# Pairs instead of eights: the layout of the one-hots behind the edge counts of a four-layer graph network

### Which function is being tuned?

```python
h = x @ W_pre + b_pre
loop_mask = (src != dst).astype(h.dtype)[:, None]
for l in range(3):
    msgs = h[src] * loop_mask
    agg = segment_sum(msgs, dst, num_segments=6250)
    x_neigh = agg @ W_conv[l] + b_conv[l]
    h = relu(concatenate([x_neigh, h], axis=-1) @ W_upd[l] + b_upd[l])
```

### Which lines change?

The one-hot tile keeps its 1024 elements and gets another order: four plates of 256, one after the other, each holding two columns side by side, so that element (plate x, lane l, column e) lies at place 256 x + 2 l + e. The operands of L1912 are then read with a stride of two elements, 4 bytes. `lane8` becomes `lane2`, each lane number written twice, read four times over. The comparison has four plates: for each plate two numbers, 4 bytes, are read again for each of the 128 lanes. The last group loses its short form and writes all 1024 elements too; its unused columns are filled with -1 ahead of time, by a memset that is moved to the front of `Windows` and now also covers the last group (704 elements where it was 312), with one semaphore count and one wait fewer behind it.

```diff
@@ Windows.on_vector
                 with dve.If(is_in_order(dve) == 1):
+                    link(dve.memset(late_bf[:, (GRPS - 1) * 2 * LATE:], -1.0))
                     dve.wait_ge(self.got, 16 * WINDOWS)
...
-                    dve.memset(near_numbers(slice(0, GRPS)), -1.0).then_inc(self.taken, 1)
-                    dve.wait_ge(self.taken, taken[0] + 1)
@@ Windows.on_tensor
-                            pe.wait_ge(self.taken, GRPS + n)
+                            pe.wait_ge(self.taken, GRPS + n - 1)
@@
-        lane8 = slab_b[:, BLKS * P:BLKS * P + SPAN * P].bitcast(BF16).rearrange("p (l e) -> p l e", e=8)
+        lane2 = slab_b[:, BLKS * P:BLKS * P + P].bitcast(BF16).rearrange("p (l e) -> p l e", e=2)
@@ first_state
-                        dve.tensor_copy(lane8, lane_bf[:].unsqueeze(2).to_broadcast([P, P, 8]))
+                        dve.tensor_copy(lane2, lane_bf[:].unsqueeze(2).to_broadcast([P, P, 2]))
@@ block_sums
-            hot = [a[:, :].bitcast(BF16).rearrange("p (l e) -> p l e", e=8) for a in spare]
+            hot = [a[:, :].bitcast(BF16).rearrange("p (x l e) -> p x l e", x=4, e=2) for a in spare]
+            lanes = lane2.unsqueeze(1).to_broadcast([P, 4, P, 2])
@@ block_sums, DVE
-                                if g < GRPS - 1:
-                                    dve.tensor_tensor(hot[t % 3], lane8, numbers.unsqueeze(1).to_broadcast([P, P, 8]),
-                                                      ALU.is_equal).then_inc(hot_ready, 1)
-                                else:
-                                    dve.tensor_tensor(hot[t % 3][:, :, 0:8:4], lane8[:, :, 0:8:4],
-                                                      numbers[:, 0:8:4].unsqueeze(1).to_broadcast([P, P, 2]),
-                                                      ALU.is_equal).then_inc(hot_ready, 1)
+                                numbers = numbers.rearrange("p (x e) -> p x e", e=2).unsqueeze(2)
+                                dve.tensor_tensor(hot[t % 3], lanes, numbers.to_broadcast([P, 4, P, 2]),
+                                                  ALU.is_equal).then_inc(hot_ready, 1)
@@ block_sums, PE
-                                    last = pe.matmul(cp[t % 2][:, u * P:(u + 1) * P], hot[t % 3][:, :, u],
-                                                     hot[t % 3][:, :, SPAN + u], start=True, stop=True)
+                                    last = pe.matmul(cp[t % 2][:, u * P:(u + 1) * P], hot[t % 3][:, u // 2, :, u % 2],
+                                                     hot[t % 3][:, 2 + u // 2, :, u % 2], start=True, stop=True)
```

### What did one profiled run look like?

How to read it: one execution, slowest core, us unless ns; L and a number is a source line. 1 busy time by engine, 2 the same in 40 slices (tenths; PEclk the granted TensorE clock), 3 DMA queues, 4 the chain that set the end, 5 groups by cost and what they waited for, 6 DMA issues and landing times. The chain is left out here.

```text
span 6669.6 us, 131028 instructions
## 1 busy us (share of the span) xinstructions
PE 5118.5 (77%) x34325; PEld 4017.5 (60%) x34494; DVE 3895.6 (58%) x12908; ACT 2906.4 (44%) x6046; POOL 3074.8 (46%) x3290
## 2 busy tenths in 40 slices
PE   0013777777737777776599999999999689999997
PEld 0003777777736777776355555544544378888887
DVE  8874666666667777676644444500000278888887
ACT  4002444444424444444333333400000179999997
POOL 3652777777736777776000000000000058888885
PEclk9998999999968999898799999999999899999999
DMA  1002222222332222221022222255655334444444
GB/s 33 2 1 53 54 54 54 54 54 54 52 45 45 54 53 53 54 53 42 14 81 83 82 81 81 101 200 192 215 190 190 130 109 140 139 139 139 139 138 120
DMA packets 347635, 594.93 MB, mean 89 GB/s; under 512 B 76767, under 2 KB 222128, under 8 KB 347216
## 3 DMA queue, kind: packets, MB, share of 16 engines
q1 hardware_dynamic: 237024, 348.44, 15.5%
q0 software_dynamic: 110192, 242.20, 15.0%
HBM read 483.72 MB, written 107.48 MB: 89 GB/s over the span
## 5 line engine op out<-in xcount | busy, mean ns | idle before, releaser
L1317 POOL DMA_INDIRECT rings<-tab,stage_idx x1840 | 1780.0, 967 | 582.3 <-issue 561.4
L1278 POOL COPY stage_idx<-dst_idx 128x4 int32 (+1 forms) x220 | 87.9, 400 | 2226.8 <-POOLq L2192 2225.6
L1288 POOL DMA_INDIRECT rings<-tab,stage_idx x880 | 912.3, 1037 | 238.7 <-issue 200.4
L1583 PE MATMUL a_x<-quarter,rings 128*128 128x128 f32 x3680 | 862.8, 318 | 0.0
L1617 ACT ACTIVATE slab_b<-a_x 128x512 f32<-128x512 f32 x460 | 274.7, 597 | 1349.0 <-PE a_x L1585 1323.8
L1524 DVE SCALAR_TENSOR_TENSOR slab_acc<-slab_acc,slab_b,a_o 128x129 f32 x1840 | 638.2, 347 | 346.4 <-PE a_o L1603 266.2
L1582 PE MATMUL a_x<-far_bf,slab_b 128*128 128x128 bf16 x1840 | 418.5, 227 | 535.1 <-DVE slab_b L1510 293.9
L1585 PE MATMUL a_x<-own,quarter 128*128 x3680 | 757.8, 290 | 0.0
L1847 DVE TENSOR_TENSOR spare<-slab_b,late 128x1024 bf16<-128x1024 bf16 x624 | 430.7, 692 | 534.1 <-PE bs_c L1912 532.2
L1912 PE MATMUL bs_c<-spare 128*128 128x128 bf16 x2548 | 700.7, 407 | 7.8 <-DVE spare L1847 5.7
L1896 PE MATMUL bs_a<-rings,slab_a 128*128 128x512 bf16 (+1 forms) x1875 | 686.4, 368 | 12.0 <-DMA rings<-adjacency 6.7
(11 more groups left out here) (427 smaller groups left out, 10115.5 us busy)
## 6 DMA issues: line engine op xcount, KB each, us to landing
rings<-adjacency SPq DMA_DIRECT2D x338, 512.0 KB
adjacency<-rings SPq DMA_DIRECT2D x169, 512.0 KB, 2.6
rings<-in_edge SPq DMA_DIRECT2D x880, 64.0 KB
rings<-tab,stage_idx POOLq DMA_INDIRECT x2720
tab<-rings SPq DMA_DIRECT2D x52, 131.0 KB, 2.2
tab<-rings SPq DMA_DIRECT2D x26, 256.0 KB, 2.1
grouped<-slab_acc POOLq DMA_INDIRECT x245, 2.1
out<-slab_x SPq DMA_DIRECT2D x1, 3072.0 KB
```

The costliest lines, as they stand in the source:

```text
L1288: pool.indirect_dma_start(out=place[:, before, k, :], out_offset=None, in_=table, in_offset=bass.IndirectOffsetOnAxis(ap=stage[:, before, ...
L1317: pool.indirect_dma_start(out=place[:, r, k, :], out_offset=None, in_=table, in_offset=bass.IndirectOffsetOnAxis(ap=stage_idx[:, half * AR ...
L1583: pe.matmul(xp[r][:, k, :], ring[:, rr, k, D + 1:D + 2].to_broadcast([P, P]), quarter[:], start=False, stop=False)
```

### How long did it take before?

| | before |
|---|---|
| time, median of 3 runs | 6672.03 us (6670.8 to 6672.99) |
| the profiled execution: its own time | 6672.59 us |
| its span, first to last instruction | 6669.6 us |
| PE busy in the span | 5118.5 us, 77% |
| PE weight loads | 4017.5 us, 60% |
| DVE busy | 3895.6 us, 58% |
| ACT busy | 2906.4 us, 44% |
| POOL busy | 3074.8 us, 46% |
| mean granted clock of PE | 0.943 |

### What did the forecast say?

PE alone was taken to set the first pass's pace, through count matmuls reading columns 16 bytes apart. 6672.6 - 424 (reading) + 4 (group ends) + 4 (last group) + 0.8 (memset) = 6257 us; range 6235 to 6400.

### Did it help?

Faster: a run takes 6.4% less time than it did.

| | before | after |
|---|---|---|
| time, median | 6671.41 us (6667.62 to 6672.99, 4 runs) | 6241.02 us (6238.18 to 6244.44, 4 runs) |
| ratio, 95% interval | | 0.9356 (0.934 to 0.9372) |
| span of the profiled execution | 6669.6 us | 6241.4 us |
| up to ACT's first copy in `block_sums` | 3302.3 us | 3305.7 us |
| first pass, from ACT's first copy to its last | 1040.3 us | 607.4 us |

The kernel is 430 us faster; 6257 was forecast. The table divides the 428.2 us between the two spans: 432.9 less in the first pass, and 3.4, 1.0 and 0.3 more in the three other parts, which the change does not touch but for the memset and the copy to `lane2`.

A forecast was written before the change was run, and what follows sets the result against it.

The forecast's parts named there:

- TensorE's reading bounds the pass, and 4 bytes cure it in full: First pass of `block_sums`: count matmuls fall from 227 to 57.5 ns each, saving 424 us; forecast case 0.68.
- neighbours come with a fetch: Count matmuls' reading: 1.77 ns fetches a fresh place with its neighbours, so columns four times closer cost a quarter, 57 ns.
- The float32 bound of 115: Upper bound for a count matmul at 4 bytes: 115 ns, from float32 transposes reading columns 4 bytes apart.
- The size of the step: One first-pass step: count block from 0.91 to 0.23 us, step from 1.57 to 0.89, over 624 steps.
- The comparison stays at 692 ns: DVE's comparison of 1024 elements keeps two elements a cycle, 692 ns, hidden behind PE's 0.89 us step; upper bound 1224.
- The wait at the group's end: PE waits some 0.35 us for DVE's comparison at each group's end, twelve times: +4 us.
- The last group: DVE sets the pace there; the full form takes 0.66 us a step against 0.59, 52 x 0.07: +4 us.
- The memset: Moved memset of 704 elements, now ahead of DVE's first work: at most +0.8 us; removal from its old place 0.
- The partly cured reading: Rival on the count matmuls: 115 ns each at 4 bytes, step 1.12 us, 6397 us; chance 0.13 with all between.
- the halved DVE: Rival on the comparison: one element a cycle, DVE paces at about 1.2 us, 6462 us; chance 0.09.
- Something else than the spacing: Rival on L1912: something other than the 16 bytes makes it slow, no change, 6677 us; chance 0.04.
- a price for each row of two: Rival on the comparison: 4.9 ns for each row, 2.65 us for 512 rows, 7405 us; chance 0.03.

The follow-up runs named there:

- the singles: Changed kernel with each one-hot column in a plate of its own (eight plates of 128, unstrided for TensorE): 6423.5 us, first pass 781.7 us.
- the halves of the change: TensorE's two read patterns alone, on the kernel before: 6239.6 us; the changed kernel with both count-matmul operands read 16 bytes apart again: 6680.5 us.
- fours: Changed kernel with the one-hot tile in two plates, four columns side by side, both operands read 8 bytes apart: 6399.8 us, first pass 755.0 us.

### Why was the prediction right, point by point?

- *TensorE's reading bounds the pass, and 4 bytes cure it in full.* Right: 57 ns a matmul against 57.5 forecast, and what decides between the ends 57.5 and 115 is now shown to be how many 16-byte pieces are read. The model "neighbours come with a fetch" held at 4, 6, 8, 16 and 32 bytes. The float32 bound of 115 was not the price of reading.
- *The size of the step.* 0.87 for 0.89. The four count matmuls were sized right; I carried over 0.66 us for the three wide ones, which was 0.64 once no spaced moving operand went ahead of them (the first of the three then starts the next one 0.21 us on, not 0.23; it is 0.21 with the weights alone at 16 bytes too, and 0.24 with the moving operand alone there). With that, 624 x 0.70 = 437 less the group ends' 4 stands against 432.3 measured; I had 424 - 4. That is 12 of the 16 us by which 6257 was too high; the last group (below) is 5 more. Of the rest, 3 us are the profiled run's distance above the median, and 4 us go the other way, in the parts outside the first pass: they grew by 4.7 us where I had 0.8.
- *The comparison stays at 692 ns.* Right, 691; and one element a cycle, which the singles show at 1215, would have cost 174 us of the pass.
- *The wait at the group's end.* Right in place and size: 0.31 us, forecast 0.35. ACT's copies, which I had as just fitting, did not gate PE: 0.2 us in the whole pass.
- *The last group.* Right that DVE leads it; mis-sized: +4 us forecast from the first four comparisons' 0.64 and an allowance, -0.7 measured, since a steady row of comparisons runs at 0.60 us. The old short form was no faster (0.59).
- *The memset.* Right where it stands: +0.8 forecast, the work behind it 0.83 us later, less 0.08 at the old place, which I had at 0. In the whole time it is lost in the wandering of these stages.
- *The rivals.* The partly cured reading (8 bytes would have been that) and the halved DVE (singles) are real states of this kernel, but of other layouts. Something else than the spacing, and a price for each row of two, are ruled out by the halves of the change and by 691 ns.

### What carries over to other kernels?

Where a matmul's moving operand is read with a stride, compare its start-to-start time with an unstrided one of the same shape, and count the 16-byte pieces that its columns lie on: at two bytes a column, 4 bytes apart was free, 6 cost half again, 8 double and 16 four times, while the weights' spacing hardly counted. Choose the layout for both engines: here pairs kept the writer at two elements a cycle and the reader at full pace, where singles lost 174 us of the pass and fours 148. After such a gain look at the stretches where another engine now leads: half a tile less to write there was worth 8 us more.

### What was unexpected of the hardware?

- The cost of reading does not go with TensorE's clock, while the pace at which columns otherwise go through does. At 16 bytes the four matmuls took 0.93 us at a granted 0.50 and 0.91 at 1.00, at 8 bytes 0.48 (at 3315.53 in the trace of the fours) and 0.45, but at 4 bytes 0.43 (rows below, granted 0.50) and 0.23. At the lower clock 8 bytes cost only a tenth more than 4.
- Spacing the weights by 16 bytes lengthened the load from 98 to 145 ns and the matmuls' pace by only 6 to 8 ns.
- Moving one subtraction of DVE by a step lengthened the steps by 0.006 us, all of it between the starts of the count matmuls, with all durations the same within 1 ns.

The count matmuls 4 bytes apart at a granted 0.50, and where they end:

```profile
3308.10 0.64 PE L1908 MATMUL bs_c<-spare 128*128 128x128 bf16 x4
...
3308.53 0.63 PE L1892 MATMUL bs_a<-rings,slab_h 128*128 128x512 bf16 x1
```
